# Layer-norm statistics of the attention stage: loaded a batch sooner, taken in other quads, two small steps moved to Pool

## The edit

Each load of `x_ln` is issued a batch sooner, when the transposes of the batch before it have been written; the statistics of batch b + 2 are taken in body b, in quads 28 to 31, 36, 38, 39 and 44, and the moments in quad 45. Epsilon is added on Pool, and the mean is subtracted there from the aggregate itself, with no negated copy. Pool's root and normalisation move from quad 13 to quad 52. One of the two reciprocals of a body moves from quad 5 to quad 10, and its quotient from quad 9 to quad 13. In the first body batch 1 is handled as well, in quads 0 to 8 and, on Pool, 9.

```diff
+    STAT_QUADS = (28, 29, 30, 31, 36, 38, 39, 44)
...
+            def load_x(n):
+
+                sp.wait_ge(act_filled, act_slot["turn_x", NX * n - 1] + 1)
+                sp.dma_start(x_ln[:, :, :], rows(x_in, n, n)).then_inc(x_loaded, 16)
+
+            load_x(1)
...
-                if b0 < B - 1:
-                    turned = slot_of("turn_x", NX * b0 + NX - 1, b0)
-                    wait(sp, act_filled, b, lambda i: turned(i) + 1)
-                    sp.dma_start(x_ln[:, :, :], rows(x_in, b, b0, 1)).then_inc(x_loaded, 16)
                 for g in range(NG):
                     G = NG * b0 + g
                     if G > 0:
                         pack(b, b0, G - 1)
+                    if g == 1 and b0 + 2 < B:
+                        load_x(b0 + 2)
+                    if G > 0:
                         if g % 2 == 0:
                             spread(b, b0, G // 2 - 1)
...
             def rsqrt(b, b0, n):
-                wait(pool, var_ready, b, lambda i: n + (i - b0) + 1)
+                pool.wait_ge(stat_step, 2 * TT * (n + 1))
+                pool.tensor_scalar(var_eps[:, :], mean_var[:, :, 1], EPS, None, ALU.add).then_inc(var_ready, 1)
+                pool.wait_ge(var_ready, n + 1)
                 pool.tensor_tensor(rstd[:, :], var_eps[:, :], c.neg_half[:, 0:TT], ALU.pow).then_inc(rstd_ready, 1)
...
-                    last = pool.tensor_scalar(x_ln[:, t, :], x_ln[:, t, :], neg_mean[:, t:t + 1], rstd[:, t:t + 1], ALU.add, ALU.mult)
+                    last = pool.tensor_scalar(x_ln[:, t, :], x_ln[:, t, :], mean_var[:, t, 0:1], rstd[:, t:t + 1], ALU.subtract, ALU.mult)
...
-                    if m == 9 and b0 > 0:
+                    if m == 13 and b0 > 0:
                         quotient(b, b0, KT * b0 - 1)
-                    if m == 13 and b0 < B - 1:
-                        rsqrt(b, b0, b0 + 1)
-                        normalise(b, b0, b0 + 1)
+                    if m == 9 and b0 == 0:
+                        rsqrt(0, 0, 1)
+                        normalise(0, 0, 1)
+                    if m == 52 and b0 + 2 < B:
+                        rsqrt(b, b0, b0 + 2)
+                        normalise(b, b0, b0 + 2)
...
-                wait(dve, stat_step, b, lambda i: 2 * TT * (n + (i - b0) + 1))
-                dve.tensor_scalar(var_eps[:, :], mean_var[:, :, 1], EPS, None, ALU.add).then_inc(var_ready, 1)
-                dve.tensor_scalar(neg_mean[:, :], mean_var[:, :, 0], -1.0, None, ALU.mult).then_inc(mean_ready, 1)
...
-                    if m == 5 and b0 > 0:
+                    if m == 10 and b0 > 0:
                         invert(b, b0, KT * b0 - 1)
                     if m == 37:
                         invert(b, b0, KT * b0)
-                    if b0 < B - 1:
-                        if 4 <= m < 4 + TT:
-                            stat(b, b0, b0 + 1, m - 4)
-                        if m == 4 + TT:
-                            moments(b, b0, b0 + 1)
+                    if b0 == 0 and m < TT:
+                        stat(0, 0, 1, m)
+                    if b0 == 0 and m == TT:
+                        moments(0, 0, 1)
+                    if b0 + 2 < B:
+                        if m in STAT_QUADS:
+                            stat(b, b0, b0 + 2, STAT_QUADS.index(m))
+                        if m == 45:
+                            moments(b, b0, b0 + 2)
```

More of the change, by code:

```diff
@@ L1047, in build_attention @@
         var_eps = sb("var_eps", [P, TT])
-        neg_mean = sb("neg_mean", [P, TT])
         rstd = sb("rstd", [P, TT])
@@ L1080, in build_attention @@
         x_loaded, res_loaded, res_ready = sem("x_loaded"), sem("res_loaded"), sem("res_ready")
-        stat_step, mean_ready, var_ready = sem("stat_step"), sem("mean_ready"), sem("var_ready")
+        stat_step, var_ready = sem("stat_step"), sem("var_ready")
         rstd_ready, xn_ready = sem("rstd_ready"), sem("xn_ready")
@@ L1246, in rsqrt @@
             def rsqrt(b, b0, n):
-                wait(pool, var_ready, b, lambda i: n + (i - b0) + 1)
+                pool.wait_ge(stat_step, 2 * TT * (n + 1))
+                pool.tensor_scalar(var_eps[:, :], mean_var[:, :, 1], EPS, None, ALU.add).then_inc(var_ready, 1)
+                pool.wait_ge(var_ready, n + 1)
                 pool.tensor_tensor(rstd[:, :], var_eps[:, :], c.neg_half[:, 0:TT], ALU.pow).then_inc(rstd_ready, 1)
             def normalise(b, b0, n):
-                wait(pool, mean_ready, b, lambda i: n + (i - b0) + 1)
                 wait(pool, rstd_ready, b, lambda i: n + (i - b0) + 1)
                 for t in range(TT):
-                    last = pool.tensor_scalar(x_ln[:, t, :], x_ln[:, t, :], neg_mean[:, t:t + 1], rstd[:, t:t + 1], ALU.add, ALU.mult)
+                    last = pool.tensor_scalar(x_ln[:, t, :], x_ln[:, t, :], mean_var[:, t, 0:1], rstd[:, t:t + 1], ALU.subtract, ALU.mult)
                 last.then_inc(xn_ready, 1)
```

## The program it belongs to

```python
x = x + 0.5 * ffn(layernorm(x))            # first FFN, leaves after_first_ffn
x = x + attention(layernorm(x))            # the change is here
x = x + 0.5 * ffn(layernorm(x))            # second FFN

def layernorm(x, eps=1e-5):
    m, v = x.mean(-1), x.var(-1)
    return (x - m) / sqrt(v + eps)

def attention(x):                          # x [16, 1024, 256], 16 heads of 16
    q, k, v = split(x @ W_qkv + b_qkv)
    attn = softmax(q @ k.T) / sqrt(256)    # per head
    return (attn @ v) @ W_out + b_out
```

## Where the time went without the edit

| | before |
|---|---|
| time, median of 3 runs | 3696.81 us (3692.55 to 3702.72) |
| profiled execution, time / span | 3694.9 / 3692.8 us |
| TensorE busy | 3432.8 us (93%) |
| VectorE busy | 3085.3 us (84%) |
| ScalarE busy | 2729.3 us (74%) |
| Pool busy | 932.9 us (25%) |
| mean granted TensorE clock | 0.969 |
| row maxima (L1354), 2048 | 2447.7 us, mean 1221 ns |
| exponentials (L1615), 4096 | 2177.5 us, mean 600 ns |
| attention statistics (L1337), 128 | 51.9 us, mean 410 ns |

### Its profile

One profiled execution on the slowest core, in us unless ns is written; L12 is line 12 of the kernel. 1 busy time (PEld: TensorE's weight loads), 2 busy tenths in 40 slices (PEclk: granted clock), 3 DMA queues, 4 the chain that ended last, 5 costly groups with the idle time before them and its releaser, 6 DMA issues. The chain is left out here.

```text
span 3692.8 us, 60507 instructions
## 1 busy us (share of the span) xinstructions
PE 3432.8 (93%) x22538; PEld 1211.2 (33%) x22538; DVE 3085.3 (84%) x4512; ACT 2729.3 (74%) x5316; POOL 932.9 (25%) x819
## 2 busy tenths in 40 slices
PE   6998489999999999999999999999999999958987
PEld 4654222232322223232323232323232322214653
DVE  6965499989899999989898989898989999807965
ACT  4740158888888888888888888888888888856730
POOL 2320311323232313232323222232323231122310
PEclk8999679999999999999999999999999999988999
DMA  3225311121212121212121211212121212112227
GB/s 102 92 93 222 119 30 42 42 54 42 57 41 73 29 68 31 70 42 53 42 62 45 54 50 45 54 42 53 42 54 42 64 40 56 34 41 92 84 78 296
DMA packets 123092, 246.53 MB, mean 67 GB/s; under 512 B 34656, under 2 KB 75424, under 8 KB 108464
## 3 DMA queue, kind: packets, MB, share of 16 engines
q1 hardware_dynamic: 115712, 208.06, 20.0%
q10 hardware_dynamic: 7088, 34.61, 2.3%
HBM read 121.91 MB, written 51.38 MB: 47 GB/s over the span
## 5 line engine op out<-in xcount | busy, mean ns | idle before, releaser
L1354 DVE TENSOR_REDUCE attn_part_max<-attn_ps 128x2 f32<-128x1024 f32 x2048 | 2447.7, 1221 | 271.1 <-PE attn_ps L1490 230.0
L1615 ACT ACTIVATE attn_probs<-attn_ps 128x512 f32<-128x512 f32 x4096 | 2177.5, 600 | 402.3 <-PE attn_ps L1502 402.1
L1502 PE MATMUL attn_ps<-attn_q_rows,attn_k_rows 50*128 50x512 f16 x4096 | 1274.8, 385 | 30.1 <-ACT attn_probs L1615 19.2
L1490 PE MATMUL attn_ps<-attn_k_rows,attn_q_rows 48*128 48x512 f16 x4096 | 1136.3, 389 | 67.8 <-DVE attn_part_max L1354 63.0
L1516 PE MATMUL attn_ps<-attn_probs,attn_v_ones 128*32 128x512 f32 x8192 | 1096.6, 607 | 0.7 <-ACT attn_probs L1615 0.7
L1502 PEld LDWEIGHTS attn_ps<-attn_q_rows,attn_k_rows 50*128 50x128 f16 x4096 | 308.2, 94 | 1310.1 <-ACT attn_probs L1615 1225.0
L1490 PEld LDWEIGHTS attn_ps<-attn_k_rows,attn_q_rows 48*128 48x128 f16 x4096 | 226.3, 94 | 226.9 <-DVE attn_part_max L1354 208.8
L1266 POOL TENSOR_TENSOR attn_xn_t<-attn_o_packed,attn_inv_wide 128x1024 f32<-128x1024 f32 x32 | 75.5, 2358 | 764.1 <-DMA attn_inv_wide<-inverse_denominators 726.0
L1516 PEld LDWEIGHTS attn_ps<-attn_probs,attn_v_ones 128*32 128x32 f32 x8192 | 161.4, 108 | 247.6 <-issue 127.2
L1442 PE MATMUL attn_ps<-attn_xn_parts,attn_w_qk 128*128 128x256 f16 x1536 | 214.6, 278 | 5.9 <-POOL attn_xn_parts L1278 5.9
L1442 PEld LDWEIGHTS attn_ps<-attn_xn_parts,attn_w_qk 128*128 128x128 f16 x1536 | 132.1, 99 | 124.4 <-issue 104.4
(11 more groups left out here) (171 smaller groups left out, 2661.2 us busy)
## 6 DMA issues: line engine op xcount, KB each, us to landing
attn_q_rows<-attn_parts SPq DMA_DIRECT2D x384, 64.0 KB, 2.3
attn_k_rows<-attn_parts SPq DMA_DIRECT2D x384, 64.0 KB, 2.3
ffn_x_ring<-in_L_attn_x SPq DMA_DIRECT2D x16, 1024.0 KB, 5.8
attn_x_ln<-after_first_ffn SPq DMA_DIRECT2D x16, 1024.0 KB, 5.2
attn_o_packed<-attn_o_sb SPq DMA_DIRECT2D x256, 64.0 KB, 2.3
attn_inv_wide<-inverse_denominators SPq DMA_DIRECT2D x32, 512.0 KB
attn_x_res<-after_first_ffn SPq DMA_DIRECT2D x16, 1024.0 KB, 5.1
after_attention<-attn_x_res SPq DMA_DIRECT2D x16, 1024.0 KB, 8.6
```

The costliest lines, as they stand in the source:

```text
L1354: dve.tensor_reduce(part_max[:, G % 2, :, j, t, half], pair, AX.X, ALU.max).then_inc(dve_emptied, 1)
L1490: last = pe.matmul(ps[:, bank + e, :], q_rows[rows_e, G % NG, j, t * P:(t + 1) * P], k_rows[rows_e, G % NG, j, half * HALF:(half + 1) * HA ...
L1502: pe.matmul(ps[:, bank, :], k_rows[rows_e, G % NG, h // 2, kt * P:(kt + 1) * P], q_rows[rows_e, G % NG, h // 2, half * HALF:(half + 1) * H ...
L1615: act.activation(probs[:, quad % NQ, h, :], bank_of(s, b0), ACT.Exp, scale=1.0 / (SCALE * SCALE)).then_inc(act_emptied, 1)
```

## Measured

New time over old: 0.9876, so faster.

The kernel after takes 3645.68 us (median of 4 runs, 3643.01 to 3668.05) beside 3695.29 us for the kernel before in the same job: a ratio of 0.9876, 95% interval 0.984 to 0.9911. The profiled execution took 3644.4 us, its span was 3642.4 us, 50.4 us less than before.

What follows compares the result with a forecast made beforehand. TensorE, VectorE and ScalarE run nearly level, with TensorE's stops on the path setting the end. Stops 2.55 plus clock 1.2, about 3.7 us a batch, taken as 14 x 3.3 = 46 us saved: 3650 us, range 3634 to 3675.

Steps and rivals of the forecast that it cites:

- VectorE's extra work in quads 4 to 12: Quads 4 to 12: statistics, reciprocal and moments put VectorE behind, so TensorE stops for 1.13 and 1.42 us.
- the second stop costs 1.2 us more a body through the clock: After TensorE's 1.42 us stop the granted clock falls to 0.79 and 0.88, about 1.7 us, of which 1.2 counted.
- fourteen bodies gain 3.3 us each: Fourteen of the fifteen bodies with statistics gain 3.3 us each, 46 us in all; the first keeps its early ones.
- a sum of 3.7 us: Per batch: 2.55 us of TensorE stops plus 1.2 us through the lower clock, about 3.7 us.
- the clock term: After the second TensorE stop in a batch: 1.2 us counted for the lower granted clock.
- The aggregates: VectorE's aggregates, about 0.7 us, remain after the change.
- the epsilon step costs 1.53 us on VectorE: Quad 12: the moments' slow epsilon step of 1.53 us goes to Pool, with half a batch of room.
- statistics in quads with a float16 piece are nearly free: A statistic, about 0.35 us, costs about what a float16 quad leaves VectorE idle, 0.35 us.
- the quotient: Moved, it ends about 1 us before quad 17's transposes; with the broadcast load 5 us slower, about 3710 us.

## Looking back

### Why the prediction was right, and which term was mis-sized

The main cause of the 49.6 us (3695.29 to 3645.68 us) is that TensorE no longer stops for VectorE in the first quads of a body (the 64 quads of one batch), and more than half of the gain of a body is one small instruction. In the kernel before, VectorE's epsilon step, 128 x 8 elements, took 1.52 to 1.53 us in fifteen of sixteen batches and ended when the 2.13 us subtraction with which Pool splits a float16 piece ended. With statistics and moments moved one quad earlier, so that the step met an idle Pool, and nothing else changed, it took 0.17 us and a body went from 175.61 to 173.79 us. Of the whole 3.24 us a body (175.61 to 172.37 us), 1.8 us are this hold, 0.5 us of them by way of TensorE's clock. Giving the two small steps to Pool in the old place gives 0.2 us more (173.56 us), and the rest of the change, the new places of the statistics and the reciprocal, gives the last 1.2 us, of which undoing either place alone cost 0.4 and 0.5 us.

The prediction, 3650 us, in its steps:

- That VectorE's extra work in quads 4 to 12 stops TensorE twice a body, for 1.13 and 1.42 us, on the path that sets the end: right. The wait of TensorE for VectorE's row maxima fell from 2.5 us to nothing in a body, 63.0 to 26.6 us over the kernel.
- That the second stop costs 1.2 us more a body through the clock: mis-sized, more than twice too large. In the trace the lower clock came at most in every second body: bodies of 175.1 us at a granted clock of 1.00 and of 176.3 us at 0.99 took turns nearly throughout, with the same stops in both. That is 1.2 us in six of fourteen, 0.5 us on average. The estimate was made from one batch, which was one of the longer kind.
- That fourteen bodies gain 3.3 us each, reduced from a sum of 3.7 us for what might remain: near, 3.24 us, but partly by luck, since the reduction offset most of what the clock term had too much. The aggregates, for which it was made, left no wait: 2.6 us of TensorE's idle time went (2.55 us had been counted), 0.5 us of clock and about 0.1 us more. These bodies gave 45.4 us for the 46 us forecast; the other 5 us, outside them, were not forecast.
- That the epsilon step costs 1.53 us on VectorE: right as what was removed, wrong as a property of the step. It is 0.17 us of work; the rest was waiting for Pool. With the rest of the change in place the two small steps can stay on VectorE, in quad 45 where Pool is idle, for 0.2 us a body (172.58 us); a quad later, under Pool's 4.5 us bias operation, the step takes 2.83 us and the kernel 3717.52 us, slower than before. So either cure ends the hold, another engine or a place where Pool is idle, and a badly chosen place costs more than the whole gain.
- That statistics in quads with a float16 piece are nearly free, and cost in those without: right in sign. With them back in five quads without a piece and three with one, a body was 0.4 us longer, and with the reciprocal back in quad 5 0.5 us longer. A statistic took 0.42 us rather than 0.35 us, and still no wait of TensorE for VectorE was left in a body. The old kernel had both in the same five quads, where they made the stop of 1.13 us: the two costs about add up. Of the reciprocal's delay of 0.86 us, 0.4 us did not show in the body; that the second pair of banks, which lets VectorE lag a little, swallows it is likely, but was not tested by itself.
- That the quotient, Pool's use of the moved reciprocal, would end about 1 us before ScalarE's transposes want its buffer, with 3710 us for the kernel if it came 5 us late: the danger was real, and the margin was none. From the end of the reciprocal to the quotient 10.3 us passed in one batch (1896.23 to 1906.52 us), where 8.7 us had been taken from before; the transposes wait for the quotient 1.8 us over the whole kernel.

A reason for the hold stands in the Trainium skill, on the page "Advanced Engine Details and Errata", section "VectorE Performance Modes": the second SBUF port of VectorE is shared with GpSimd (Pool in the profile), and two-port instructions of VectorE and GpSimd instructions block each other. The traces agree with a block: the same instruction takes 0.17 us beside an idle Pool, and 1.53 or 2.83 us when it starts inside a Pool operation, ending with it to within 0.04 us. That this step uses two ports, no trace shows. Pool's subtraction is not lengthened: its mean is 2131 ns before and 2132 ns after, where no epsilon step on VectorE meets it.

Not every VectorE instruction is held. The seven aggregates just ahead of the step ran inside the same Pool subtraction in 0.54 us, as long as beside an idle Pool; statistics took 0.42 us beside a busy and beside an idle Pool; and the maxima, which read PSUM, have a mean of 1221 ns in both kernels.

Not tried: the earlier load of x alone. The statistics wait for a load of x only once in either trace, 12.4 us before and 12.2 us after, so it most likely makes room for the new places rather than saving time itself.

### What to carry to other kernels

An instruction of a few elements that shows a long time should be laid beside the other engines' timelines: if it ends when one of theirs ends, batch after batch, its length is probably a wait, and moving it to where that engine is idle tests this. Here moving it one step gained nearly as much (1.8 us a body) as giving it to the other engine (2.0 us). Where engines run nearly level, spread side work over the steps in which a third engine is the slow one; and measure how much of a delay a spare buffer absorbs, which here was 0.4 us of a reciprocal's 0.86 us, though a whole maximum takes 1.2 us. Look at two or three periods of a loop before taking a clock effect from one.

### What the hardware showed that was not expected

A stop of TensorE can cost more than its length, and not evenly. Stops of 1.13 and 1.42 us in every body brought the lower of the two clock levels in six of fourteen bodies, for 1.2 us each; with the 1.13 us stop alone the granted clock was 1.00 in every body. A stop of 2.52 us, with the moments under Pool's bias operation, was followed by a granted clock of 0.67 and 0.64 over 10 us, and the body was 5.42 us longer than one without the hold: the stop, and 2.90 us more of TensorE busy time. What decides in which bodies the clock falls stays open.

Pool's normalisation became slower by its form: with the negated mean added, a row tile took 554 ns; with the mean subtracted straight from the aggregates, 1219 ns, in total 154.9 us instead of 69.0 us. Hardly anything waits for it here: TensorE once, 0.8 us in the whole kernel. With the negated mean and the add in the same quad as after, eight tiles took 4.30 us again, so the place is not the reason; whether the subtraction or the operand's layout is was not tried.
